# A graph layer's sorted scatter: VectorE's add of b2 to x waits for the last group of scattered rows

## The edit

VectorE waits for the landing of the last group's scatters, the fifth count of `edges_sent`, before it adds b2 to x. The add itself and everything else stay as they were.

```diff
                 dve.wait_ge(x_loaded, q * (16 * (len(X_SPANS) + 1)) + 16 * (len(X_SPANS) + 1))
+                dve.wait_ge(edges_sent[GROUPS - 1], q * (CHUNKS * 16 * GROUP) + CHUNKS * 16 * GROUP)
                 nc.vector.tensor_tensor(x_sb[:, :].rearrange("p (b n) -> p b n", n=NODE_OUT),
                                         x_sb[:, :].rearrange("p (b n) -> p b n", n=NODE_OUT),
                                         b2_sb[:, :].unsqueeze(1).to_broadcast([P, BLOCKS, NODE_OUT]), ALU.add)\
```

## The program it belongs to

```python
seg_sum = segment_sum(edge_attr, row, num_segments=N)
seg_max = segment_max(edge_attr, row, num_segments=N)
cnt = segment_sum(ones((edge_attr.shape[0], 1)), row, num_segments=N)
seg_mean = seg_sum / maximum(cnt, 1.0)
seg_max = where(cnt > 0, seg_max, 0.0)
h = concatenate([seg_sum, seg_max, seg_mean, u[batch]], axis=1)
h = relu(h @ W1 + b1)
return x + (h @ W2 + b2)
```

## Where the time went without the edit

| quantity | value |
|---|---|
| median time | 4179.78 us |
| span of the profiled execution | 4182.5 us |
| GpSimd busy | 3047.7 us, 73% of the span |
| TensorE busy (matmuls) | 2945.1 us, 70% |
| VectorE busy | 2474.7 us, 59% |
| ScalarE busy | 1835.6 us, 44% |
| scatters (line 443): count, mean | 3125, 972 ns |
| mean granted TensorE clock | 0.683 of full speed |

### One profiled run, no edit

The page is one execution under the profiler, slowest core; times in us unless marked ns, Lnnn a source line. Parts: engine busy times, 40 slices in busy tenths (PEclk is TensorE's granted clock), DMA queues, the critical chain, the costliest instruction groups (busy, mean ns, idle before and its releaser), DMA issues.

```text
span 4182.5 us, 86513 instructions
## 1 busy us (share of the span) xinstructions
PE 2945.1 (70%) x19988; PEld 2213.7 (53%) x19988; DVE 2474.7 (59%) x10126; ACT 1835.6 (44%) x5913; POOL 3047.7 (73%) x3143
## 2 busy tenths in 40 slices
PE   5677668876666666666666678777886777768757
PEld 3455446654444444444444456666665555546645
DVE  5466438863333333333343368888885777748867
ACT  4444444454444444444444444444444444443435
POOL 5777777777777777777777777777777777777740
PEclk8577558865555555555555578888886888858878
DMA  7899974411111111111111143433322333224434
GB/s 297 334 381 376 344 276 119 119 26 26 25 26 26 26 26 26 26 26 26 25 26 26 47 116 105 119 107 118 105 80 67 85 95 94 66 61 122 126 91 135
DMA packets 410045, 454.49 MB, mean 109 GB/s; under 512 B 65003, under 2 KB 381461, under 8 KB 409621
## 3 DMA queue, kind: packets, MB, share of 16 engines
q1 hardware_dynamic: 309876, 401.37, 29.2%
q0 software_dynamic: 100000, 51.40, 5.1%
HBM read 221.50 MB, written 231.02 MB: 108 GB/s over the span
## 4 chain that ended last, share of the span: by engine, by line
POOL 47%; issue 22%; DVE 12%; PE 10%; DMA 7%; POOLq 1%; ACT 1%; DVEq 1%; SPq 0%; ACTq 0%
POOL sorted_rows L443 47%; DVE peak_ps L819 4%; DMA sorted_rows<-edges,position 4%; PE misc_ps L535 3%; DMA edges<-in_edge_attr 3%; PE start_ps L504 2%; DVE raised L802 2%; PE place_ps L508 1%; DVE picked L748 1%; PE same_ps L477 1%; DVE raised L831 1%; PE place_ps L510 1%; DVE hot_owner L739 1%; ACT start_sb L627 1%; PE same_ps L480 1%
## 5 line engine op out<-in xcount | busy, mean ns | idle before, releaser
L443 POOL DMA_INDIRECT sorted_rows<-edges,position x3125 | 3038.8, 972 | 982.6 <-issue 937.3
L508 PE MATMUL place_ps<-start_sb,lent 98*128 98x128 bf16 x3125 | 858.9, 275 | 968.0 <-DVE rank_f L748 965.0
L627 ACT ACTIVATE start_sb<-start_ps 98x128 bf16<-98x128 f32 x3125 | 867.5, 278 | 1210.3 <-PE place_ps L510 597.0
L748 DVE CUSTOM_DVE_ANT_0 picked<-place_ps,hot_owner 128x128 bf16<-128x128 f32 x3125 | 864.4, 290 | 411.3 <-PE place_ps L510 356.7
L504 PE MATMUL start_ps<-hot_owner,hot_block 128*98 128x128 bf16 x3125 | 945.6, 303 | 176.1 <-ACT start_sb L627 133.8
L508 PEld LDWEIGHTS place_ps<-start_sb,lent 98*128 98x128 bf16 x3125 | 390.5, 125 | 1064.7 <-DVE rank_f L748 1045.1
L510 PE MATMUL place_ps<-hot_owner,lent 128*128 128x128 bf16 x3125 | 873.7, 280 | 0.0
L504 PEld LDWEIGHTS start_ps<-hot_owner,hot_block 128*98 128x98 bf16 x3125 | 470.7, 151 | 756.0 <-ACT start_sb L627 631.8
L760 DVE SCALAR_TENSOR_TENSOR position<-rank_c,src_f 128x5 int32<-128x5 f32 x625 | 104.0, 166 | 1182.4 <-DMA sorted_rows<-edges,position 1142.1
L480 PE MATMUL same_ps<-lent 98*128 98x128 bf16 x3125 | 706.0, 285 | 0.0
L648 ACT ACTIVATE lent<-hot_t_ps 98x256 bf16<-98x256 bf16 x625 | 239.8, 384 | 1018.6 <-PE hot_t_ps L464 1017.9
(11 more groups left out here) (84 smaller groups left out, 1732.2 us busy)
## 6 DMA issues: line engine op xcount, KB each, us to landing
sorted_rows<-zeros SPq DMA_DIRECT2D x110, 1568.0 KB, 17.1
win<-sorted_rows SPq DMA_DIRECT2D x56, 1344.0 KB
edges<-in_edge_attr SPq DMA_DIRECT2D x625, 80.0 KB
sorted_rows<-edges,position POOLq DMA_INDIRECT x3125
win<-sorted_rows SPq DMA_DIRECT2D x28, 1008.0 KB
win<-sorted_rows SPq DMA_DIRECT2D x14, 1680.0 KB
win<-sorted_rows SPq DMA_DIRECT2D x14, 1568.0 KB
win<-sorted_rows SPq DMA_DIRECT2D x14, 896.0 KB
```

Source lines behind the costliest of these rows:

```text
L443: nc.gpsimd.indirect_dma_start(out=rows[:, :], out_offset=bass.IndirectOffsetOnAxis(ap=position[:, t:t + 1], axis=0), in_=edges[:, k, j * ...
L508: nc.tensor.matmul(place_slot(j), hot_block_t[:, slot, j * P:(j + 1) * P], start_sb[:, j, :], start=True, stop=False)
L627: nc.scalar.activation(start_sb[:, j, :], start_ps[0:BLOCKS, 0:P], ACT.Copy)\
L748: nc.vector.tensor_tensor_reduce(out=picked[:, j, :], in0=place_slot(j), in1=hot_owner[:, t, :], scale=1.0, scalar=0.0, op0=ALU.mult, op1= ...
```

## Expected

The prediction took GpSimd's serial issue of the last scatters to bound the kernel there; -6.11 us for the long scatter plus 0.2 us for the add's overhang made -5.9 us, giving 4173.9 us, range 4171.4 to 4176.4 us.

## Measured

The kernel needs nearly the same time, 0.17% less.

After the change the kernel takes 4174.72 us (median of 20 runs, 4169.61 to 4178.97), against 4181.41 us (4177.24 to 4188.19) in 20 runs of the kernel before on the same chip. The ratio is 0.9983 with a 95% interval from 0.9976 to 0.9989: 7.1 us less, between 4.6 and 10.0 us, or 0.17% of the time. (The difference of the two medians is 6.7 us.) The forecast was 4173.9 us, 5.9 us less than the 4179.78 us of the three runs that were known.

The account below looks back on a forecast made before the run.

Parts of the forecast that it names:

- GpSimd's issue bounds the kernel at that point: At the last scatters, GpSimd issues one after another; the first window load waits for the last landing, VectorE idles 23.92 us.
- The long scatter is caused by the add: Among the last scatters, one takes 7.07 us against 0.96 because issue seems to stand still during VectorE's add of b2.
- The rival: Long scatter only coincided with the add: nothing gained, add exposed up to 4186.5 us; slower by over 0.2% had chance 0.03.
- The size of the saving: The long scatter falls from 7.07 to 0.96 us, so everything up to the last scatter's landing comes 6.11 us earlier.
- The add fits beside the first window load: After the last landing, the 6.67 us add runs within 6.75 us until the window has landed; 0.2 us allowed for overhang.
- The closing stage keeps its pace: The later halves run at their own pace, merely sooner; no late start of some tenths adds up over them.
- The sum: Whole kernel: -6.11 us for the scatter plus 0.2 us for the add's overhang gives -5.9 us, 0.14% of the time.
- below 0.2%: Whole kernel: gain stays under the bound of 8.4 us; a time within 0.2% had chance 0.87, faster 0.10.

## Looking back

### Why the prediction was right

**The cause.** The kernel became 0.17% faster (ratio 0.9983, 0.9976 to 0.9989) because VectorE's add of b2 to x, 6.67 us long with both operands in SBUF, no longer holds up GpSimd's issue of a scatter. Before, one of the last 13 scatters took 7.07 us instead of 0.96, and everything behind it, the landing, the first window load and the closing stage, came later by that much. With the add left in its old place and only b2 moved to PSUM the kernel took 4173.94 us, the same as with the add moved (4174.72 us) and as with no add (4174.20 us), against 4180.5 us with the add as it was. With b2 in PSUM the add took 6.69 us beside the scatters, and those that began within it took 0.95 or 0.96 us each.

**GpSimd's issue bounds the kernel at that point: right.** With the add done twice at its old place VectorE was still idle for 23.75 us before the first fold of the closing stage (its first work on a loaded window), and yet the kernel took 5.3 us longer (1.7 to 9.2 us by the interval).

**The long scatter is caused by the add: right.** The rival was that the long scatter stood beside the add by chance. In the two other profiled kernels that kept the add beside the scatters, with both operands in SBUF, a scatter was held to 0.84 or 0.85 us past the add's end, wherever it had begun: 7.93 us long with only a wait put behind the add, and 8.30 and 6.42 us with two adds. No other scatter in the traces of before, after and the four experiments took more than 1.64 us.

The trace before shows the same hold, in small, all through the scattering. Line 739 compares two operands in SBUF, in 0.41 or 0.49 us. The 225 scatters that began 0.04 us or more after the start of such an instruction (or of the one maximum of line 819 that reads SBUF alone), with over 0.15 us of it to go, all ended 0.82 to 0.85 us after its end. The 20 that began within 0.03 us of its start took 0.95 or 0.96 us, and VectorE's instruction took 0.45 to 0.56 us instead. One of each kind:

```profile
128.52 0.49 DVE L739 TENSOR_TENSOR hot_owner<-owner,iota_b 128x640 bf16<-128x640 bf16 x1
128.60 1.24 POOL L443 DMA_INDIRECT sorted_rows<-edges,position  x1 [0.30 <-issue]
...
395.54 0.56 DVE L739 TENSOR_TENSOR hot_owner<-owner,iota_b 128x640 bf16<-128x640 bf16 x1
395.57 0.96 POOL L443 DMA_INDIRECT sorted_rows<-edges,position  x1 [0.30 <-issue]
```

The 292 scatters that began while line 819 took maxima with one of its two operands in PSUM, 0.63 us each, took 0.95 to 0.97 us.

The Trainium skill, page "SBUF — State Buffer", section "Who interferes with whom", says that a VectorE instruction with two inputs in SBUF contends with a GpSimd instruction that reads SBUF, since its second input comes through a read port that the two engines share, and that the one which started first keeps it. The traces agree in 7.07 us against 0.96 us; a scatter has its row numbers and its rows of features in SBUF. They agree on the order too, with one difference: a scatter that came first lengthened VectorE's instruction by less than 0.1 us, not by its own 0.96 us. The same section reports a probe in which an instruction of this kind did not hold up a DMA of GpSimd's; for this scatter the runs here show that it does.

**The size of the saving: 6.11 us forecast, 5.8 to 6.3 us in the traces.** The sum took it that the scatter would fall to 0.96 us. In the trace after one scatter has 1.64 us: it begins among six short VectorE instructions that stand just ahead of the add's old place, and seems to be held by them. In the trace before, the scatter ahead of the long one was longer too; what held it was not tried:

```profile
4007.19 1.34 POOL L443 DMA_INDIRECT sorted_rows<-edges,position  x1 [0.30 <-issue]
```

In excess over 0.96 us per scatter it is 0.38 + 6.11 = 6.49 us before and 0.68 us after: 5.81 us less. With the add left out it is 0.67 us, hence 5.82 us. With only a wait put behind the add the held scatter has 7.93 - 0.96 = 6.97 us, and against that the saving is 6.3 us. The forecast's 6.11 us lies between; that it came so near rests in part on luck: the 0.38 us before and the 0.68 us after, both left out of the sum, partly cancel.

**The add fits beside the first window load: right, to some tenths.** The forecast let the moved add run while the first window is loaded, and allowed 0.2 us for what sticks out. From the load's issue to VectorE's first fold it is 6.63 us after the change, 6.45 us with no add and 6.28 to 6.54 us in the traces with the add beside the scatters.

**The closing stage keeps its pace: right, as far as two traces can tell.** The forecast was that the later halves only come sooner. From the first fold to the end it took 143.51 us before (4038.99 to 4182.50) and 143.93 us after (4026.37 to 4170.30), at the same granted TensorE clock of 0.89 of full speed (stretch, us, the busy time and number of instructions of TensorE's matmuls, its weight loads, VectorE, ScalarE and GpSimd, then granted clock, DMA share and GB/s; before and after):

```profile
4038.99:4182.50 143.51, 108.58 (x546) 85.96 (x546) 121.35 (x126) 75.21 (x280) 0.00 (x0) 0.89 0.47 146
4026.37:4170.30 143.93, 108.98 (x546) 85.83 (x546) 121.28 (x126) 75.08 (x280) 0.00 (x0) 0.89 0.47 145
```

In the traces of the four experiments it took 142.8 to 146.3 us at clocks of 0.86 to 0.88, so a difference of 0.4 us is within what varies.

**The sum.** -5.8 to -6.3 us from the scatters and +0.1 to +0.35 us for the add make -5.5 to -6.2 us from the traces; the forecast was -5.9 us and the medians give -6.7 us (4181.41 to 4174.72), with an interval of the ratio that holds them all. The 12.2 us between the two profiled spans (4182.5 and 4170.3 us) are no measure of it: 7.28 us of them had come about before the scatter that the add had held. That the forecast time is only 0.8 us off is in part luck: it started from 4179.78 us, 1.6 us below the median of the 20 runs. The gain was forecast to stay below 0.2%; the measured 0.17% does, though its interval reaches 0.24%.

### What to carry to other kernels

A VectorE instruction that seems free because VectorE is idle can still stop GpSimd's DMA issue, as this one with two operands in SBUF did: look for a scatter whose duration jumps, and compare its end with that of the VectorE instruction beside it. Two cures worked alike here, to move the instruction to where no such DMA is issued (beside an ordinary window load), or to put one of its operands into PSUM. When the gain is a tenth of a per cent, take its size from many runs and its cause from rows around the place, not from the difference of two profiled spans.

### What was not expected

Short VectorE instructions with a single tensor operand in SBUF seem to hold scatters too: six subtractions of a constant on 98 x 128 numbers, 0.88 us together, go with a scatter of 1.63 or 1.64 us in the three kernels in which no add with two operands in SBUF followed them beside the scatters. It ended 0.78 us after VectorE's short instructions in all three (in the trace after at 4003.20 us against 4002.42). No run took these instructions away, so this is not shown. It is not so for every such instruction: with only a wait put behind the add, a scatter began at 4010.49 us, within a reciprocal that ran from 4010.23 to 4011.00 us, and took 0.96 us.

The place in the scatter at which it stands still looks to be early: it ends 0.78 to 0.85 us after VectorE's instruction, and undisturbed it takes 0.96 us in all. Between two adds 0.03 us apart one scatter got through (it ended at 4008.37 us, 0.84 us after the first add's end). The two held scatters together had 12.80 us above 0.96 us each, a little less than the 13.36 us of the two adds.

The short holds during the scattering add up: in the trace before, the scatters that began ahead of 4000 us have some 31 us in all above 0.96 us each. How much of this lies on the path, and how much of it putting an operand into PSUM would give back, was not tried.

The add is hardly slower with b2 read from PSUM (6.69 us) or beside the window loads (6.69 us) than at its old place (6.67 us).
